# Layer norm, cross-attention and a sparse feed-forward on one core: queries and keys by seven block products, projections and attention in one block

### What is the reference?

```python
# x, ctx: 32 sequences x 64 tokens x 512, fp32; 32 query heads, 4 key/value heads, head size 128
xn = layernorm(x)
h = concatenate([ctx, xn], axis=1)                 # 128 keys per sequence
q, k, v = xn @ Wq, h @ Wk, h @ Wv                  # 512x4096, 512x512, 512x512
attn = softmax(q k^T / sqrt(128)); x = x + (attn v) @ Wo          # Wo 4096x512
xf = layernorm(x)
inter = xf @ c1.T @ c2.T                            # rank 16, then 1792 columns
idx = argmax of each block of 32 columns            # 56 chosen columns a token
x = x + relu(xf @ w1[idx].T) @ w2[idx]
```

### What does the change do?

Queries and keys are no longer computed by eight block products but by seven (Strassen's scheme in Winograd's form): two tiles of 512 tokens, two halves of the 512 inputs and two heads make a job. Sums of weight blocks and of token blocks are formed first, on GpSimd, then split; the seven products P1 to P7 (6 passes each) are combined in PSUM and by adds on VectorE. There are 40 jobs: 4 for the keys of the context (two groups of 2) and 36 for the keys and queries of x (two groups of 18), each group preceded by its values. Queries now go to DRAM and come back for attention. Attention no longer projects queries: a slot has scores, 12 passes of output projection, transposes and 3 passes of values. The first 8 batches of attention run between the products of the last 4 jobs. Both stages share one program block, and buffers have fixed places in SBUF. The middle feed-forward tiles are unrolled instead of looped.

```diff
-                    scores(bT, bg, j)
-                    project_out(T, g, cg, j, range(TC))
-                    project_q(T, g, j, chunks[:1])
-                    transpose(batch)
-                    project_q(T, g, j, chunks[1:])
-                    times_v(bT, bg, j)
...
+class Project:
+    KIND = [0, 0, 1, 1]
+    PAIR = [0, 1, 0, 1]
+    JOBS = [2, 2, 2 + HEADS // 2, 2 + HEADS // 2]
+    FIRST_JOB = [0, 2, 4, 4 + 2 + HEADS // 2]
+    ALL_JOBS = FIRST_JOB[3] + JOBS[3]
+    UNITS = 8
+    TILE_SETS = 3
+    S4, A22, A11, A12, S1, S2, S3 = range(7)
...
+    def store_v(self, sp, e, v):
+        number = 8 * e + v
+        T, m = 2 * self.PAIR[e] + v // 4, v % 4
+        sp.wait_ge(self.v_low, number + 1)
+        for half in range(2):
+            to = self.v_d[self.KIND[e], T, :, :, :, 2 * m + half].rearrange("s g t d -> t (s g) d")
+            of = self.vo[half * L:(half + 1) * L, number % 2].rearrange("p s (g d) -> p (s g) d", g=GROUPS)
+            sp.dma_start(to, of.bitcast(F32)).then_inc(self.v_stored[number % 2], 16)
+    def weight_sums(self, pool, job):
+        if job >= self.ALL_JOBS:
+            return
+        nc, raw = self.nc, self.wraw[:, job % 2]
+        pool.wait_ge(self.w_loaded[job % 2], 16 * (job // 2 + 1))
+        nc.gpsimd.tensor_tensor(raw[:, self.RAW_S1], raw[:, self.RAW_A21], raw[:, self.RAW_A22],
+                                ALU.add).then_inc(self.s_sum, 1)
+        nc.gpsimd.tensor_tensor(raw[:, self.RAW_S3], raw[:, self.RAW_A11], raw[:, self.RAW_A21],
+                                ALU.subtract).then_inc(self.s_sum, 1)
+        pool.wait_ge(self.s_sum, 4 * job + 1)
+        nc.gpsimd.tensor_tensor(raw[:, self.RAW_S2], raw[:, self.RAW_S1], raw[:, self.RAW_A11],
+                                ALU.subtract).then_inc(self.s_sum, 1)
+        pool.wait_ge(self.s_sum, 4 * job + 3)
+        nc.gpsimd.tensor_tensor(raw[:, self.RAW_S4], raw[:, self.RAW_A12], raw[:, self.RAW_S2],
+                                ALU.subtract).then_inc(self.s_sum, 1)
...
+    def token_sums(self, pool, e):
+        nc, xf = self.nc, self.xf
+        self.plain_ready(pool, e, 6)
+        nc.gpsimd.tensor_tensor(xf[:, self.B11], xf[:, self.B12], xf[:, self.B11], ALU.subtract).then_inc(self.t_sum, 1)
+        self.plain_ready(pool, e, 8)
+        pool.wait_ge(self.t_sum, 4 * e + 1)
+        nc.gpsimd.tensor_tensor(xf[:, self.B12], xf[:, self.B22], xf[:, self.B12], ALU.subtract).then_inc(self.t_sum, 1)
+        pool.wait_ge(self.t_sum, 4 * e + 2)
+        nc.gpsimd.tensor_tensor(xf[:, self.B22], xf[:, self.B22], xf[:, self.B11], ALU.subtract).then_inc(self.t_sum, 1)
+        pool.wait_ge(self.t_sum, 4 * e + 3)
+        nc.gpsimd.tensor_tensor(xf[:, self.B21], xf[:, self.B21], xf[:, self.B22], ALU.subtract).then_inc(self.t_sum, 1)
...
+    def high_sums(self, act, e, which):
+        act.wait_ge(self.t_sum, 4 * e + [1, 2, 3, 4][which])
+        if which < 3:
+            wait(act, self.p_done[7], self.FIRST_JOB[e])
+        else:
+            act.wait_ge(self.v_done, 8 * (e + 1))
+        of = self.xf[:, [self.B11, self.B12, self.B22, self.B21][which]]
+        self.nc.scalar.activation(self.sums(e, which)[:, 0], of, ACT.Copy).then_inc(self.t_high, 1)
...
+    def high_w1(self, act, job):
+        if job >= self.ALL_JOBS:
+            return
+        act.wait_ge(self.s_sum, 4 * job + 3)
+        wait(act, self.p_done[7], job - 1)
+        self.nc.scalar.activation(self.wop[:, job % 2, self.A11:, 0], self.wraw[:, job % 2, self.RAW_A11:],
+                                  ACT.Copy).then_inc(self.w_high1, 1)
...
+    def copy_bank(self, act, job, done, head, tile, copied):
+        act.wait_ge(done, job + 1)
+        wait(act, self.q_stored[job % 2], 32 * (job // 2))
+        self.nc.scalar.activation(self.qo_part(job, head, tile), self.of_bank(job, self.bank_a(job)), ACT.Copy,
+                                  scale=SCALE if self.is_key(job) else 1.0).then_inc(copied, 1)
+    def copy_p1(self, act, job):
+        self.copy_bank(act, job, self.p_done[1], 0, 0, self.p1_copied)
+    def copy_u2(self, act, job):
+        self.copy_bank(act, job, self.p_done[6], 0, 1, self.u2_copied)
...
+    def high_v(self, act, e, v):
+        number = 8 * e + v
+        act.wait_ge(self.v_done, number + 1)
+        wait(act, self.v_stored[number % 2], 32 * (number // 2))
+        self.nc.scalar.activation(self.vo[:, number % 2, 0], self.bank_v(e, v)[:], ACT.Copy).then_inc(self.v_high, 1)
...
+    def add_bank(self, dve, job, bank, head, tile, added):
+        part, of = self.qo_part(job, head, tile), self.of_bank(job, bank)
+        self.nc.vector.scalar_tensor_tensor(part, of, SCALE if self.is_key(job) else 1.0, part,
+                                            ALU.mult, ALU.add).then_inc(added, 1)
+    def add_c11(self, dve, job):
+        dve.wait_ge(self.p1_copied, job + 1)
+        dve.wait_ge(self.p_done[2], job + 1)
+        self.add_bank(dve, job, self.bank_c(), 0, 0, self.c11_added)
...
+    def product(self, job, number, bank, weights, tokens, start):
+        for c in range(2):
+            at = slice(c * DH, (c + 1) * DH)
+            last = three_passes(self.nc, bank[:], [self.wop[:, job % 2, weights, s, at] for s in range(2)],
+                                [tokens[:, s, c] for s in range(2)], start and c == 0, c == 1, True)
+        last.then_inc(self.p_done[number], 1)
+    def p1(self, pe, job):
+        e = self.group_of(job)
+        pe.wait_ge(self.w_low1, job + 1)
+        if job < 2:
+            pe.wait_ge(self.v_low, 4)
+        wait(pe, self.c21_copied, job - 1)
+        self.product(job, 1, self.bank_a(job), self.A11, self.plain(e, self.B11), True)
+    def p2(self, pe, job):
+        e = self.group_of(job)
+        wait(pe, self.c11_added, job)
+        self.product(job, 2, self.bank_c(), self.A12, self.plain(e, self.B21), True)
+    def p3(self, pe, job):
+        e = self.group_of(job)
+        pe.wait_ge(self.w_low2, job + 1)
+        pe.wait_ge(self.c22_added, job + 1)
+        self.product(job, 3, self.bank_b(job), self.S4, self.plain(e, self.B22), False)
+    def p4(self, pe, job):
+        e = self.group_of(job)
+        pe.wait_ge(self.w_low2, job + 1)
+        pe.wait_ge(self.t_low, 4 * e + 4)
+        pe.wait_ge(self.u3_copied, job + 1)
+        self.product(job, 4, self.bank_a(job), self.A22, self.sums(e, 3), False)
+    def p5(self, pe, job):
+        e = self.group_of(job)
+        pe.wait_ge(self.t_low, 4 * e + 1)
+        wait(pe, self.c12_added, job - 1)
+        self.product(job, 5, self.bank_b(job), self.S1, self.sums(e, 0), True)
+    def p6(self, pe, job):
+        e = self.group_of(job)
+        pe.wait_ge(self.t_low, 4 * e + 3)
+        pe.wait_ge(self.p1_copied, job + 1)
+        self.product(job, 6, self.bank_a(job), self.S2, self.sums(e, 2), False)
+    def p7(self, pe, job):
+        e = self.group_of(job)
+        pe.wait_ge(self.t_low, 4 * e + 2)
+        pe.wait_ge(self.u2_copied, job + 1)
+        self.product(job, 7, self.bank_a(job), self.S3, self.sums(e, 1), False)
...
+    def load_step(self, sp, u):
+        if u >= self.STEPS:
+            return
+        T, g, pr = u // GROUPS, u % GROUPS, self.project
+        at = u % 2
+        if u == 0:
+            sp.wait_ge(pr.p_done[3], pr.FIRST_JOB[3])
+        elif u == 1:
+            sp.wait_ge(pr.w_low2, pr.ALL_JOBS)
+        else:
+            sp.wait_ge(self.s_done, TB * (u - 1))
+        lat = 2 + T // 2
+        queries = pr.FIRST_JOB[lat] + 2 + HG // 2 * (g + 1) - 1
+        for job in (queries - 1, queries):
+            sp.wait_ge(pr.q_stored[job % 2], 32 * (job // 2 + 1))
+        sp.dma_start(self.q[at][:].rearrange("p i b t -> p i (b t)"),
+                     self.q_d[T, g].rearrange("i p n -> p i n")).then_inc(self.q_loaded[at], 16)
+        if u == 1:
+            sp.wait_ge(pr.p_done[3], pr.ALL_JOBS - 1)
+        sp.dma_start(self.k[at][:], self.k_d[:, T, g].rearrange("k p n -> p k n")).then_inc(self.k_loaded[at], 16)
+        if u == 0:
+            for i in range(2):
+                sp.wait_ge(pr.v_stored[i], 32 * 16)
+        elif u >= 2:
+            sp.wait_ge(self.pv_done, TB * (u - 1))
+        for kind in range(2):
+            sp.dma_start(self.v[at][kind * L:(kind + 1) * L].rearrange("p s b d -> p s (b d)").bitcast(F32),
+                         self.v_d[kind, T, :, g].rearrange("s t b d -> t s (b d)")).then_inc(self.v_loaded[at], 16)
...
+    def exponentials(self, act, k):
+        if k >= self.SLOTS:
+            return
+        act.wait_ge(self.max_done, k + 1)
+        wait(act, self.prob_done, self.HALVES * k)
+        for i in range(4):
+            last = self.nc.scalar.activation(self.e[:, i], self.s_ps[:, i * KEYS:(i + 1) * KEYS], ACT.Exp,
+                                             bias=self.negmax[:, i:i + 1], accum_out=self.total[:, i:i + 1])
+            if i % 2:
+                last.then_inc(self.e_done, 1)
+    def high_probT(self, act, k):
```

(252 more changed lines are left out.)

1209 lines of the change are left out of this document (593 added, 616 removed).

### Where does the old version spend its time?

One profiled execution on the slowest core, in us unless ns is written; L12 is line 12 of the kernel. 1 busy time (PEld: TensorE's weight loads), 2 busy tenths in 40 slices (PEclk: granted clock), 3 DMA queues, 4 the chain that ended last, 5 costly groups with the idle time before them and its releaser, 6 DMA issues. The chain is left out here.

```text
span 1569.6 us, 21479 instructions
## 1 busy us (share of the span) xinstructions
PE 1538.0 (98%) x7624; PEld 1254.5 (80%) x7624; DVE 696.2 (44%) x1415; ACT 740.4 (47%) x1989; POOL 393.7 (25%) x311
## 2 busy tenths in 40 slices
PE   7999989999999999999999999999999999999999
PEld 5888866888888888888888888888777777787776
DVE  4334115444444444444444444444575355564644
ACT  3323246555555555555555555555652532313222
POOL 1111122333333333333333333333333500000000
PEclk9999999999999999999999999999999999999999
DMA  5877871324333424333333343243324212011010
GB/s 187 261 219 221 263 260 48 128 75 161 110 132 109 135 95 161 111 129 110 112 118 107 128 168 108 95 134 109 124 61 154 75 31 71 1 40 40 27 41 27
DMA packets 109969, 183.87 MB, mean 117 GB/s; under 512 B 39856, under 2 KB 43952, under 8 KB 106544
## 3 DMA queue, kind: packets, MB, share of 16 engines
q1 hardware_dynamic: 109296, 178.42, 34.4%
q10 hardware_dynamic: 576, 4.19, 0.9%
HBM read 140.64 MB, written 41.94 MB: 116 GB/s over the span
## 5 line engine op out<-in xcount | busy, mean ns | idle before, releaser
L730 POOL TENSOR_TENSOR at_wo_s<-at_wo_raw,at_wo_s 128x512 fp32r<-128x512 f32 x128 | 166.0, 1298 | 443.7 <-ACT at_wo_s L813 443.7
L850 DVE TENSOR_REDUCE at_negmax<-at_s_ps 128x4 f32<-128x512 f32 x128 | 88.5, 691 | 301.0 <-PE at_s_ps L927 301.0
L724 POOL TENSOR_TENSOR sh_wq_s<-wq_raw,sh_wq_s 128x512 fp32r<-128x512 f32 x126 | 163.9, 1301 | 229.4 <-ACT sh_wq_s L751 229.4
L75 PE MATMUL at_acc<-at_wo_s,at_o 128*128 128x512 f32 x512 | 212.4, 415 | 1.8 <-POOL at_wo_s L730 1.6
L793 ACT ACTIVATE at_e<-at_s_ps,at_negmax 128x128 f32<-128x128 f32 x512 | 180.8, 365 | 63.2 <-DVE at_negmax L850 63.1
L77 PE MATMUL at_acc<-at_wo_s,at_o 128*128 128x512 f32 x512 | 201.3, 393 | 0.0
L75 PE MATMUL at_q_ps<-sh_xT,sh_wq_s 128*128 128x512 f32 x480 | 197.6, 412 | 3.0 <-PEq L266 3.0
L76 PE MATMUL at_acc<-at_wo_s,at_o 128*128 128x512 f32 x512 | 199.4, 389 | 0.0
L76 PE MATMUL at_q_ps<-sh_xT,sh_wq_s 128*128 128x512 f32 x480 | 188.6, 393 | 0.0
L77 PE MATMUL at_q_ps<-sh_xT,sh_wq_s 128*128 128x512 f32 x480 | 188.5, 393 | 0.0
L804 ACT ACTIVATE at_probT<-at_pT_ps 128x512 fp32r<-128x512 f32 x128 | 76.5, 598 | 198.9 <-PE at_pT_ps L937 198.9
(11 more groups left out here) (147 smaller groups left out, 2841.6 us busy)
## 6 DMA issues: line engine op xcount, KB each, us to landing
wq_raw<-wq SPq DMA_DIRECT2D x128, 256.0 KB, 3.0
at_wo_raw<-wo SPq DMA_DIRECT2D x128, 256.0 KB, 2.6
v_d<-kv_v_out SPq DMA_DIRECT2D x16, 1024.0 KB, 5.6
sh_xT<-xnT_d SPq DMA_DIRECT2D x16, 1024.0 KB, 7.1
at_v<-v_d SPq DMA_DIRECT2D x32, 512.0 KB, 6.5
xnT_d<-kv_h SPq DMA_DIRECT2D x16, 512.0 KB, 9.6
kT_d<-kv_k_out SPq DMA_DIRECT2D x8, 1024.0 KB, 6.0
at_k<-kT_d SPq DMA_DIRECT2D x16, 512.0 KB, 4.6
```

Of the source, the lines that this page charges most:

```text
L75: nc.tensor.matmul(out, sh, mh, start=start, stop=False)
L724: nc.gpsimd.tensor_tensor(wq_s[:, j % 2, 1], wq_raw[:, j % RAW], wq_s[:, j % 2, 0], ALU.subtract).then_inc(wq_low, 1)
L730: nc.gpsimd.tensor_tensor(wo_s[:, head % 2, 1], wo_raw[:, head % 2], wo_s[:, head % 2, 0], ALU.subtract).then_inc(wo_low, 1)
L850: nc.vector.tensor_reduce(negmax[:], s_ps[:], AXIS.X, ALU.max, negate=True).then_inc(max_done, 1)
```

### How fast was the old version?

| what | value |
|---|---|
| median of three runs | 1573.4 us (1572.29 to 1573.96) |
| profiled execution: its time, its span | 1571.31 us, 1569.6 us |
| busy TensorE, VectorE, ScalarE, GpSimd | 1538.0, 696.2, 740.4, 393.7 us |
| granted TensorE clock | 1.00 (full) in all slices |
| window 0 to 20 us: TensorE busy, DMA share | 8.63 us, 0.95 at 307 GB/s |
| window 40 to 190 us (keys and values): TensorE busy, DMA share | 150.00 us, 0.82 at 252 GB/s |
| window 190 to 260 us: TensorE busy | 61.59 us |
| window 260 to 1100 us (queries, attention, output): TensorE busy | 839.60 us |
| window 1100 to 1240 us: TensorE busy | 134.15 us |
| ScalarE copy of 128x512 from PSUM, mean | 0.60 us |
| VectorE low part of 128x512 from PSUM, mean | 0.69 us |

### Faster or slower?

Run time went up by 2.3%.

The kernel after takes 1610.8 us, the median of four runs (1600.5 to 1613.2), against 1573.5 us before, the median of four: a ratio of 1.0226, 95% interval 1.018 to 1.0271, so 37 us slower. The profiled executions have spans of 1610.5 and 1569.6 us. Columns of the row behind the span: busy us (share of the span) x instructions; the rows behind it show the 40 slices of the span in tenths.

The account below looks back on a forecast made before the run. TensorE was taken to bound the kernel. Terms: 1573 - 55 + 12 (lost overlap) + 8 + 8 + 5 - 4 = 1547 us, put at 1540 because allowances may overlap or vanish; range 1515 to 1572.

Parts of the forecast that it names:

- The passes taken away: Query and key projections on TensorE: 1680 passes instead of 1536 plus 384, 240 fewer at 0.231 us, 55 us less.
- Late output weights: Attention steps: 3.5 MB loaded ahead of the next output weights takes 11 us, more than two slots; 8 us allowed.
- The hand-over between the stages: Jobs mixing projection and attention, together with the four group starts: 5 us added.
- Start: Start and drain of the kernel: both shorter, giving back 4 us.
- Stores of values: Value units: each stores 0.5 MB per 2.8 us through two buffers; 8 us added.
- The loop between ScalarE and VectorE: Attention slots: about 4.7 us, 12 us allowed over 120 slots; slow side 5.2 us, about 1595 us; chance of slower 0.10.

Follow-up runs that it names:

- the two late loads mended: Kernel after, with step loads cut into six parts, one a slot, and the second attention step's load issued earlier: 1538.6 us, ratio 0.9769 to the kernel before.

### Why was the prediction wrong?

The prediction was 1540 us, between 1515 and 1572, with a chance of 0.87 for faster; the kernel took 1610.8 us and was 37 us slower.

**Main cause.** Every attention step loads 3.5 MB of queries, keys and values in a row, and the output weights of the next slots stand behind them in the same queue. ScalarE waited 56 us for them in 13 places between 605 and 1195 us, held back the copies that TensorE needed, and TensorE paused; behind the longer pauses, in six of the 13 places, its granted clock fell to half (1.2 GHz). With nothing changed but that load cut into six parts, one a slot, the kernel took 1548.5 us, 62 us less, which is more than the whole slowdown. With the weights on a second queue and no load cut it took 1560.0 us (there the values also came apart from the queries and keys by themselves). Both kernels move as many bytes as the slow one, so what stood in front of the weights was the cause, not the amount of traffic.

**The passes taken away (right).** I counted 240 passes of 0.231 us, 55 us. The trace has exactly 240 fewer. In the kernel as it was, TensorE's busy time fell by only 33.9 us, because passes behind pauses ran at the lower clock; with the two late loads mended it was 58.6 us below that of the kernel before.

**Late output weights (the step that failed).** The prediction had worked out that 3.5 MB at 307 GB/s take 11 us, more than two slots (3584 KB take 12 us, to be exact), and then allowed 8 us in all "for late weights". The mechanism was right, the term eight times too small: taking the late weights away gave back 62 us. Two things were left out. First, 11 us against two slots of lead should have been set against each of the steps: weights were late by 4.3 us on average in 13 of them, on an engine that was nearly as loaded as TensorE (its loop with VectorE ran at 4.35 of 4.8 us a slot) and so could make up only 0.4 us a slot afterwards. Second, the sum counted only idle time and had no term for the clock. Loading in parts took away 37.3 us of idle time and 22.4 us of busy time with the same instructions, so the slower passes cost 0.6 times as much as the pauses, on top of them. The Trainium skill, TensorE: Matmul & The Clock Gate, section HAM oscillation — how this bites in real kernels, describes a kernel whose waits for DMA make the clock fall again and again; this trace agrees, with a mean granted clock of 0.69 in the 8 us around a pause of 1.87 us, where it was 1.00 before. It differs in how often: the kernel that the Trainium skill describes there pays at every wait, this one in six places of 13. By that page of the Trainium skill the waits had to be priced twice, and I priced them once.

**The hand-over between the stages (too small).** I allowed 5 us together for the jobs in which projection and attention are mixed and for the starts of the four groups of jobs. The second step's queries could be loaded only when the last projection weights had left their buffer, and their load stood behind stores: TensorE waited 14.2 us for them. Loading them one job earlier gave 1603.2 us, 8 us less and within the spread of the runs, and 10 us beside the load in parts, which is beyond it.

**Start (wrong sign).** I gave back 4 us for a shorter start and drain. In the first 60 us TensorE idles 23.3 us instead of 11.4, at a mean clock of 0.84 instead of 1.00. The longest of it is 10.6 us in which the value units wait for their banks, while ScalarE waits for sums from GpSimd and for stores of values; what each of the two costs wasn't tried.

**Stores of values (too small, as far as the trace tells).** I allowed 8 us because the value units store 0.5 MB each through two buffers. TensorE waited 16.4 us in six places for a bank of values to come free, the 10.6 us at the start among them, and ScalarE waited 37.2 us in 17 places for such stores. No run changed the stores, so the term has no measured price.

**The loop between ScalarE and VectorE (my way to the slow side, not what happened).** In every slot ScalarE and VectorE hand copies, maxima and exponentials to each other. I named this loop as the strongest reason for a slower kernel, at about 4.7 us a slot plus waits and 1595 us in all, and put 12 us into the sum. It runs at 4.35 us, seen only in the slots behind a pause. Undisturbed slots take 4.8 us, the time of TensorE's own work, inside the 4.6 to 4.9 us that I had forecast for it. The loop cost nothing by itself, and that 1595 us lies near the measured time is luck. I had added durations of four exponentials at 0.37 us, where they start 0.35 us apart and copies about 0.5 us apart.

Added up, the way from 1518 us (1573 less the 55 of the passes) to 1610.8 us is 62 us of late weights, 10 us of hand-over and 20 us of the rest, where the prediction had 29 us and then took 7 off. The rest stays open: with both loads mended the kernel takes 1538.6 us, 35 us less than before and 20 short of the full 55. The trace places it in the projections, where TensorE waits 38 us (15.1 for banks of values, 14.5 for copies and adds of the products, 6.7 for the first weights, 1.9 for a bank of transposes), against 11.4 us in the first stage before, which is all of the 26.7 us of idle time more; no run tried any of them.

### What carries over to other kernels?

When data starts to travel through DRAM, look at what stands behind each new large transfer in the same queue, and compare the time it takes with the lead of the small loads behind it, once for every time it happens. An in-order engine that waits for a load withholds everything it would have done for others; if that engine is nearly as loaded as the bottleneck, the wait is not made up. Cut the large load into parts between the small ones before judging the change, and price the pauses of TensorE with the slower clock that may stand behind them; here a place with a fall of the clock cost about 6 us and one without about 2.

### What did the runs show of the hardware?

- TensorE lost its full clock behind short pauses in a stretch of normal work: from 605 to 1195 us it fell to 0.50 for some 3.5 to 7 us in the six places with a pause of 1.87 to 2.71 us, and in none of the seven whose pauses were at most 1.14 us. That is no rule: in the run with both loads mended the clock stayed at 1.00 behind a pause of 1.83 and one of 2.90 us, between 1130 and 1141 us. With the pauses gone, the granted clock from 605 to 1100 us went from 0.97 to 1.00.
- A small load is less late when it comes on another queue than the large one in front of it: 256 KB of weights were late by 4.3 us on average (13 times, 605 to 1195 us) behind 3.5 MB in their own queue, and by 1.4 us (23 times) when they came on another, where the large load also came in two pieces.
- ScalarE's instructions overlap: a 128x512 copy that lasts 0.60 us was followed by the next 0.5 us later (963.40 and 963.93 us above, 0.63 us long), and VectorE likewise started 0.6 us apart on operations of 0.69 us. A chain of such operations on one engine is shorter than the sum of its durations, here 4.35 us where the sum gave 4.7.
